# A two-layer graph block on 8 cores: another way to the first head's attention row, node degrees summed on ScalarE, idle products on TensorE, and new instruction orders

**Trace summary.** One profiled execution on the slowest core, in us unless ns is written; L12 is line 12 of the kernel. 1 busy time (PEld: TensorE's weight loads), 2 busy tenths in 40 slices (PEclk: granted clock), 3 DMA queues, 4 the chain that ended last, 5 costly groups with the idle time before them and its releaser, 6 DMA issues.

```text
span 202.2 us, 3729 instructions; the slowest of 8 cores (199.0 to 202.2 us)
## 1 busy us (share of the span) xinstructions
PE 184.4 (91%) x1256; PEld 165.9 (82%) x1256; DVE 147.7 (73%) x397; ACT 134.3 (66%) x277; POOL 101.6 (50%) x145
## 2 busy tenths in 40 slices
PE   0248988999999999999999999999999999999993
PEld 0135957869898898998989989899999997999792
DVE  4369999969889369286988785669764986896443
ACT  3065589967999999699599969461797357423300
POOL 7327049981576869468965676320662542132000
PEclk9999999999999999999999999999988999999998
DMA  4899530020000030011000000300000000000023
GB/s 127 242 244 268 135 132 0 23 84 3 0 0 0 5 94 10 5 51 53 3 0 0 0 3 0 107 0 3 0 0 0 3 0 0 3 0 2 3 96 111
DMA packets 8330, 9.16 MB, mean 45 GB/s; under 512 B 748, under 2 KB 7160, under 8 KB 8312
## 3 DMA queue, kind: packets, MB, share of 16 engines
q1 hardware_dynamic: 8312, 8.93, 14.5%
HBM read 7.88 MB, written 1.05 MB: 44 GB/s over the span
## 4 chain that ended last, share of the span: by engine, by line
PE 72%; DVE 13%; ACT 5%; DMA 5%; issue 4%; SPq 1%; ACTq 0%; DVEq 0%
PE bank L354 20%; PE bank L356 19%; PE bank L355 19%; PE bank L461 7%; DMA y<-L_gnn_W_heads 5%; DVE q L1162 4%; ACT p L809 2%; DVE pT_lo L1331 1%; DVE pT_lo L1204 1%; PE bank L382 1%; PE bank L570 1%; PE bank L560 1%; PE bank L470 1%; DVE Wh_lo L1223 1%; ACT p L786 1%
## 5 line engine op out<-in xcount | busy, mean ns | idle before, releaser
L1204 DVE TENSOR_TENSOR pT_lo<-bank,pT_hi 128x512 fp32r<-128x512 f32 x40 | 25.9, 684 | 16.3 <-ACT pT_hi L729 16.3
L809 ACT ACTIVATE p<-p,nm 128x512 f32<-128x512 f32 x40 | 28.5, 726 | 0.0
L1588 POOL TENSOR_SCALAR yb<-yb 128x512 f32<-128x512 f32 x20 | 12.8, 648 | 28.0 <-ACT yb L834 28.0
L1162 DVE CUSTOM_DVE_ANT_0 q<-mask,bank,some 128x512 f32<-128x512 bf16 x36 | 24.9, 744 | 1.7 <-issue 1.5
L354 PE MATMUL bank<-pT_hi,Wh_hi 128*128 128x512 f32 x64 | 25.6, 400 | 0.0
L356 PE MATMUL bank<-pT_hi,Wh_lo 128*128 128x512 f32 x64 | 25.0, 391 | 0.0
L355 PE MATMUL bank<-pT_lo,Wh_hi 128*128 128x512 f32 x64 | 25.0, 390 | 0.0
L729 ACT ACTIVATE pT_hi<-bank 128x512 fp32r<-128x512 f32 x40 | 21.6, 600 | 3.0 <-PE bank L461 2.1
L1593 POOL TENSOR_TENSOR h_lo<-yb,h_hi 128x512 fp32r<-128x512 f32 x14 | 17.9, 1299 | 9.0 <-ACT h_hi L729 9.0
L461 PE MATMUL bank<-ident,p 128*128 128x128 f32 x144 | 19.2, 274 | 0.6 <-DVE p L1200 0.5
L786 ACT ACTIVATE p<-q,f1col 128x512 f32<-128x512 f32 x28 | 18.3, 723 | 0.5 <-DVE g L1162 0.4
(11 more groups left out here) (219 smaller groups left out, 583.3 us busy)
## 6 DMA issues: line engine op xcount, KB each, us to landing
p<-adj SPq DMA_DIRECT2D x2, 512.0 KB, 10.5
xb<-x SPq DMA_DIRECT2D x2, 512.0 KB, 8.1
p<-L_gnn_W_out SPq DMA_DIRECT2D x1, 1024.0 KB, 17.0
xa<-x SPq DMA_DIRECT2D x2, 256.0 KB, 2.8
y<-L_gnn_W_heads SPq DMA_DIRECT2D x2, 256.0 KB, 10.4
yb<-L_gnn_W_heads SPq DMA_DIRECT2D x2, 256.0 KB, 12.1
xa<-adj_turned SPq DMA_DIRECT2D x1, 512.0 KB, 6.5
y<-adj_turned SPq DMA_DIRECT2D x1, 512.0 KB, 7.4
```

Source lines behind the costliest of these rows:

```text
L809: nc.scalar.activation(p[:, t, :], p[:, t, :], ACT.Exp, bias=nm[:, n % 2, t:t + 1], accum_out=rsum[:, t:t + 1]).then_inc(unit_exp, 1)
L1162: nc.vector.tensor_tensor_reduce(out=q[:, t, :], in0=mask[:, t, :], in1=psum("row", n)[:, :], scale=some[:, t:t + 1] if n else 1.0, scalar ...
L1204: tt(pT[1][:, jt, :], psum(tr_step(n), jt)[:, :], f32(pT[0][:, jt, :]), ALU.subtract).then_inc(probs_lo, 1)
```

**Timings so far.**

| what | value |
|---|---|
| time, median of 2 runs | 203.47 us (202.99 to 203.95) |
| the profiled execution: its time, and the span on its slowest core | 204.04 us, 202.2 us |
| spans of the 8 cores | 199.0 to 202.2 us |
| busy share of TensorE, VectorE, ScalarE, GpSimd | 91%, 73%, 66%, 50% |
| TensorE busy from 40 to 150 us | 109.61 of 110 us |
| TensorE waiting for the normalised nodes ahead of its first transposes | 6.1 us |
| first attention product of unit 0 starts | 34.89 us |
| the 32 degree products, first start to the next product's start | 145.24 to 148.84 us |
| TensorE's share of the chain that ended last | 72% |

**Task.**

```python
h = relu(layernorm(x))                       # x: 16 graphs x 512 nodes x 256
# layer 0: graph attention, 4 heads, then one output attention unit, FFN, layernorm
Wh   = h @ W[head];  f1 = Wh @ a1;  f2 = Wh @ a2
e    = leaky(f1[:, None] + f2[None, :], 0.01)
attn = softmax(where(adj > 0, e, -1e9))      # 512 x 512 per graph and head
hcat = concat over heads of elu(attn @ Wh)
out  = elu(same attention with W_out, a_out on hcat)
x    = x + layernorm(relu(out @ w1 + b1) @ w2 + b2 + out) * gamma + beta
# layer 1: messages
h    = relu(layernorm(x));  deg = adj.sum(axis=1)
x    = x + deg * (h @ Wi.T + b) + adj @ (h @ Wj.T)
```

**Patch.**

- The first head's row is no longer made as two rows, split and spread. `first_row` multiplies the broadcast weight column straight with the transposed nodes, six products of 512 columns, so that the row stands on all partitions at once. The column f1 comes from 24 products of 2 columns (`first_column`), in two halves.
- The degrees are summed by ScalarE: four copies of 128x512 adjacency entries with an accumulated sum, two early (`degrees(0)`) and two (`degrees(1)`) between the value copies and the probability copies of unit 0. The 32 products on TensorE go.
- Products whose results nobody reads: the 30 `wake` products become 19 ahead of the first transposes, 22 between the steps of unit 0, and 27 after unit 8 where the degrees stood.
- Head 1's projection of graph 0 gets banks of its own, which frees the bank order ahead of the first attention products.
- The low parts of unit 8's ELU move from GpSimd to VectorE, and the orders of all engines are rewritten in the first 45 us and in the last 60 us.

```diff
@@ TensorE: the first row and column @@
             def first_row():
                 pe.wait_ge(first_wa_set, 1)
-                to = bank("featrow", 0, first_lo, 1)
+                to = bank("row", 0, unit_masked, NT)
+                for k in range(KC):
+                    pe.wait_ge(hT_hi, k + 1)
+                    for part in Wa_first:
+                        mm(to[:, :], part[:, k, 1:2].broadcast_to([P, P]), hT[0][:, k, :], start=k == 0 and part is Wa_first[0], stop=False,
+                           skip_group_check=True)
                 for k in range(KC):
                     pe.wait_ge(hT_lo, k + 1)
-                    last = split3(to[0:2, :], cut(Wa_first, ALL, k), cut(hT, ALL, k), k == 0, k == KC - 1)
-                last.then_inc(first_psum, 1)
+                    last = mm(to[:, :], Wa_first[0][:, k, 1:2].broadcast_to([P, P]), hT[1][:, k, :], start=False, stop=k == KC - 1,
+                              skip_group_check=True)
+                last.then_inc(unit_row, 1)
+            def first_column(half):
+                pe.wait_ge(hT_lo, KC)
+                to = bank("firstcol", half, first_col_copied, half + 1)
+                for tt in range(2):
+                    for k in range(KC):
+                        last = split3(to[:, cols(tt, 2)], cut(hT, ALL, k, cols(2 * half + tt)), cut(Wa_first, ALL, k),
+                                      k == 0 and tt == 0, k == KC - 1)
                 last.then_inc(first_col_psum, 1)
...
+            def idle(to, count):
+                for _ in range(count):
+                    mm(to[:, 0:O], ident_r[:, :], avec[:, :], start=True, stop=True, skip_group_check=True)
...
@@ TensorE: the order @@
             spread_attention_vectors(1)
+            idle_first(9)
+            idle_first(10)
             make_hT(0)
...
             first_row()
-            wake(6)
+            first_column(0)
             project(0, 0, 0)
-            spread(0)
-            first_column()
+            first_column(1)
             project(0, 0, 1)
-            wake(7)
-            wake(8)
-            wake(9)
             project(0, 1, 0)
+            project(0, 1, 1)
             feature_rows(0)
+            idle_attention(5)
             transposes(0, 0)
-            project(0, 1, 1)
+            idle_attention(6)
             transposes(0, 1)
+            idle_attention(7)
             spread(1)
+            feature_columns(0)
+            idle_attention(4)
+            attention(0, 0)
             spread(2)
-            feature_columns(0)
-            attention(0, 0)
             make_hT(1)
...
             output_attention(8, 1)
-            degrees()
+            idle_output(14)
+            idle_output(13)
             ffn_up(0, 0)
@@ ScalarE @@
+            def degrees(half):
+
+                act.wait_ge(ld_adj[half], 16)
+                for t in (2 * half, 2 * half + 1):
+                    last = nc.scalar.activation(M[t // 2][:, cols(t % 2, 2), :].rearrange("p t o -> p (t o)"),
+                                                pp[1][:, t, :].bitcast(I32), ACT.Copy, accum_out=deg[:, t:t + 1])
+                last.then_inc(deg_made, 1)
...
             weights_hi(2)
+            degrees(0)
             weights_hi(3)
...
             values_hi(0, 0, 1)
-            feature_rows(0)
+            values_hi(0, 1, 0)
             prob_hi(0, 0)
             prob_hi(0, 1)
-            values_hi(0, 1, 0)
-            values_hi(0, 1, 1)
+            degrees(1)
             prob_hi(0, 2)
...
+            elu_exp(8, 1)
+            out_values(1, 0)
+            out_values(1, 1)
             leaky(9, (3,))
-            elu_exp(8, 1)
             elu_hi(8, 0)
@@ VectorE @@
             weigh(1)
+            masked(0, 0)
+            masked(0, 1)
+            rows_with_edges(0)
             weigh(2)
-            first_lo_row()
+            maximum(0, 0)
             weigh(3)
-            masked(0, 0)
-            rows_with_edges(0)
+            rows_with_edges(1)
             split_wa()
...
             elu(8, 1)
+            elu_lo(8, 0)
             maximum(9, 1)
             out_values_lo(1, 0)
             out_values_lo(1, 1)
             inverse(9, 0)
+            elu_lo(8, 1)
```

More of the change, by code:

```diff
@@ L54, in bank_of @@
         return 0
-    if step == "row" and n < 2:
-        return (4, 7)[n]
+    if step == "row" and n == 0:
+        return 4
+    if step == "proj" and n in (2, 3):
+        return (5, 7)[n - 2]
+    if step == "firstcol":
+        return TR[n]
     if step == "featrow":
@@ L60, in bank_of @@
         return LATE_BANKS[step][n]
-    return {"featcol": 0, "row": 3, "feat": 0, "deg": 1}.get(step, GA[n % 2])
+    return {"featcol": 0, "row": 3, "feat": 0, "idle": 1}.get(step, GA[n % 2])
 def gnn_kernel(nc, x, adj, adj_turned, W_heads, a_heads, W_out, a_out, w1, b1, w2, b2, ln_gamma, ln_beta, W_msg_turned, b_msg, out):
@@ L115, in gnn_kernel @@
         wa_f = sb("wa_f", [P, KC, 2 * H])
-        ones_r = sb("ones_r", [P, 2], F32R)
-        ones_f = sb("ones_f", [P, 2])
         q = sb("q", [P, NT, N])
@@ L158, in gnn_kernel @@
         first_wa_made, first_wa_step, first_wa_set = sem("first_wa_made"), sem("first_wa_step"), sem("first_wa_set")
-        first_psum, first_hi, first_lo = sem("first_psum"), sem("first_hi"), sem("first_lo")
         first_col_psum, first_col_copied = sem("first_col_psum"), sem("first_col_copied")
         adj_float, mask_made = sem("adj_float"), sem("mask_made")
-        deg_psum, deg_made = sem("deg_psum"), sem("deg_made")
+        deg_made = sem("deg_made")
         edge_max, some_made = sem("edge_max"), sem("some_made")
@@ L281, in f1_of, with proj @@
             return fo[:, :, 0] if u == OUT else f1col[:, b, :, u]
+        def proj(b, h, half):
+            return 2 + half if (b, h) == (0, 1) else half
         def head_count(b, h):
@@ L369, in spread_attention_vectors, with idle_first, idle_attention, idle_output @@
                 last.then_inc(avec_psum, 1)
-            def wake(count):
+            def idle(to, count):
+                for _ in range(count):
+                    mm(to[:, 0:O], ident_r[:, :], avec[:, :], start=True, stop=True, skip_group_check=True)
+            def idle_first(count):
                 pe.wait_ge(ids_round, 1)
-                pe.wait_ge(wa_made, 2 * KC)
-                for _ in range(count):
-                    mm(ps[OT[1]][:, 0:O], ident_r[:, :], avec[:, :], start=True, stop=True, skip_group_check=True)
+                pe.wait_ge(avec_made, 1)
+                idle(psum("proj", 0), count)
+            def idle_attention(count):
+                pe.wait_ge(unit_masked, NT)
+                idle(ps[OT[0]], count)
+            def idle_output(count):
+                idle(bank("idle", 0, unit_transposed, 1), count)
             def make_hT(b):
@@ L388, in first_row @@
                 pe.wait_ge(first_wa_set, 1)
-                to = bank("featrow", 0, first_lo, 1)
+                to = bank("row", 0, unit_masked, NT)
[4 more added lines that the diff above has]
+                           skip_group_check=True)
                 for k in range(KC):
                     pe.wait_ge(hT_lo, k + 1)
-                    last = split3(to[0:2, :], cut(Wa_first, ALL, k), cut(hT, ALL, k), k == 0, k == KC - 1)
-                last.then_inc(first_psum, 1)
[L395 to L400, removed]
-                              skip_group_check=True)
+                    last = mm(to[:, :], Wa_first[0][:, k, 1:2].broadcast_to([P, P]), hT[1][:, k, :], start=False, stop=k == KC - 1,
+                              skip_group_check=True)
+                last.then_inc(unit_row, 1)
[6 more added lines that the diff above has]
+                                      k == 0 and tt == 0, k == KC - 1)
                 last.then_inc(first_col_psum, 1)
@@ L433, in spread @@
                     last.then_inc(unit_row, 1)
[L434 to L437, removed]
                 else:
@@ L444, in project @@
                 pe.wait_ge(wp_lo, h + 1)
-                to = bank("proj", half, values_lo_made, 2 * head_count(b, h) + half + 1)
+                if (b, h) == (0, 1):
+                    pe.wait_ge(wa_made, 2 * KC * (1 + 2 * half))
+                to = bank("proj", proj(b, h, half), values_lo_made, 2 * head_count(b, h) + half + 1)
                 for tt in range(2):
@@ L477, in attention @@
                 if n == 0 and part == 0:
-                    pe.wait_ge(wa_made, 2 * KC)
+                    pe.wait_ge(unit_masked, NT)
+                    pe.wait_ge(values_lo_made, 2 * head_count(0, 1) + 1)
                 for jt in (2 * part, 2 * part + 1):
@@ L521, in out_project @@
                         pe.wait_ge(feat_lo, 1)
-                        pe.wait_ge(unit_masked, 2 * NT)
+                        pe.wait_ge(values_lo_made, 2 * head_count(0, 1) + 2)
                     for tt in range(2):
@@ L587, in gather @@
```

(113 more changed lines are left out.)

**Estimate beforehand.** TensorE was taken to bound the middle, leaving gains at the start and around the first output unit. Terms of 1.4, 1.0 and 0.2 us sum to 2.6 us, 203.47 to 200.9 us; predicted 200.8 us, between 198.7 and 203.2 us.

**After the run.** Run time went down by 1.2%.

The changed kernel took 201.62 us (median of 21 runs) against 203.96 us for the kernel before (median of 20 runs): a ratio of 0.9883, 95% interval 0.986 to 0.9906, or about 2.4 us less. The ratio compares fast runs alone; 6 of the 21 runs of the changed kernel were slow, with one or more cores at a lower clock.

A forecast was written before the change was run, and what follows sets the result against it.

The forecast's parts named there:

- The leaky step of the first unit 2.4 us earlier: Start, on VectorE: the row made without split and before the masks should bring unit 0's leaky step forward by about 2.4 us.
- Of that only 1.4 us kept: Start: nearly full VectorE, with the second graph's split nodes, and ScalarE, with two degree sums, leave 1.4 us of gain.
- The output stage, 1.0 us kept of 1.5 us: First output unit: full-width products hold TensorE's clock for some 17 feed-forward products, worth 1.5 us; 1.0 us kept.
- The wait for the ELU's low parts: First output unit: the second feed-forward half still waits for low parts near 150.9 us, so 1.0 of 1.5 us is kept.
- The late orders, 0.2 us of gain: Tail, where TensorE is full: the new orders there were priced at 0.2 us.
- The way to a slower kernel, by ScalarE's degree sums: Rival: degree sums delay unit 1's exponentials, TensorE stalls in the forties, clock falls; 204.5 us, no chance of its own.

**Why the prediction was right.**

The forecast was 200.8 us, a gain of 2.6 us; 201.62 us and a ratio of 0.9883 (0.986 to 0.9906) were measured, a gain of 2.4 us. The main cause is the front. Up to graph 1's first feature-row product it became 1.8 us shorter (29.23 to 27.45 us in the median of the cores, counted from the first node transpose; 1.4 us counted from graph 0's last normalised node tile), and it keeps this only because idle products hold TensorE's clock there: with those 41 products left out the kernel took 204.04 us, a ratio of 1.001 to the kernel before. The second part is the output stage, 0.83 us, by the same clock. That the sum came out so close is in part luck: a loss of 0.5 us was not foreseen, 0.2 us of expected gain did not come, and the front's gain hung on a clock that the forecast did not price there.

- **The leaky step of the first unit 2.4 us earlier.** Right: it moved by 2.50 us (10.38 to 7.88 us after the first node transpose). With unit 0's masks put back behind the weighings on VectorE, and the first value copy back ahead of the column copies on ScalarE, it stood at 9.49 us; so 1.6 us of it is this order, and 0.9 us goes with the rest of the change.
- **Of that only 1.4 us kept, because VectorE and ScalarE are nearly full there.** The size was near: 1.8 us was kept by one cut, 1.4 us by the other. The reason holds in part. 0.74 us was given back between the leaky step and graph 1's product, and both engines go through that stretch almost without a pause (VectorE 4.83 and 4.97 of 5 us busy from 25 to 30 and from 30 to 35 us, ScalarE 5.00 and 4.50). With the old order the leaky step moved back by 1.6 us and graph 1's product by only 0.92 us. But from 27.22 us on the chain of waits runs through TensorE's own list, idle products and all. On three cores that kept their clock with 22 of the idle products left out, the stretch took 19.23 to 19.28 us instead of 19.54 to 19.60 us; so about 0.3 us of what was given back is the price of these products.
- **What the prediction left out in the front: the clock.** It priced the idle products of the front at nothing. Without any of them TensorE was busy for 3.06 of 5 us from 25 to 30 us on one core, and the granted clock was 0.50, 1.2 GHz, in the next 5 us; all eight cores lost it somewhere between 27 and 38 us. The kernel before kept 1.00 in those stretches. It had 30 idle products of its own, and 12 products of a projection stood between unit 0's transposes. The change moved these ahead: from graph 0's first feature-row product to the first attention product TensorE of core 7 was busy for 6.55 of 7.66 us before, and for 7.32 of 8.11 us in the changed kernel, 22 idle products included. So the early chain is the cause of the gain, and the filled gaps are its condition.
- **The output stage, 1.0 us kept of 1.5 us.** Close: 0.83 us was measured. The reason given, that full-width products hold the clock where two-column products lose it, was the right one: with 32 two-column products in place of the 27 idle ones the clock fell to 0.50, the stretch went from 7.59 to 9.61 us and the kernel took 202.66 us. The wait for the ELU's low parts that the prediction set against it is there too, 0.49 and 0.52 us.
- **The late orders, 0.2 us of gain.** Wrong: from the last unit's first transpose to TensorE's last product it took 45.30 us instead of 45.25 us. There was next to no gap to close: on core 7 TensorE was busy for 44.49 of 45 us there before and for 44.67 us in the changed kernel.
- **A loss that was not foreseen.** Between graph 1's product and unit 8's attention the kernel lost 0.51 us. The row of unit 4 was moved ahead of two other steps and now waits 0.56 us for a low part, since it shares a bank with a projection issued shortly before. With that row back at its old place alone this part took 91.59 us instead of 92.22 us, counted from unit 1's first transpose.
- **The way to a slower kernel, by ScalarE's degree sums.** Not seen. The two late sums ran from 26.71 to 27.94 us on core 7, some 0.6 us each where 0.8 us was forecast. The clock stayed at 1.00 there, and unit 1's first transpose followed graph 1's product after 5.04 to 5.09 us, as before (5.04 to 5.06 us).
- **A risk that was not seen.** The new f1 column puts 24 products of two columns into the front, of the kind that the forecast held to lower the clock behind the degrees. On one core of the profiled execution the clock fell to 0.50 just behind the first 12 of them, from 16.6 to 26.8 us, and graph 1's product came after 32.76 us instead of 27.45 us. That these products are the cause was not tested.

**What to carry to other kernels.**

When a chain ahead of a full TensorE is shortened, look at the gaps in TensorE's own work behind it: here the granted clock of the next stretch decided whether the gain stayed, and products that nobody reads kept it, for 0.3 us of their own. Look also at every group of narrow products that the change puts in. A chain of waits that is cut at one engine was here paid back in part at the next full engine, so price it at the first instruction where TensorE is full again, not at the step that was moved. Before a step is moved ahead, see which buffer it shares with the steps now just before it.

**What the runs showed of the hardware.**

- TensorE can show 5.00 of 5 us busy while its granted clock is at 0.50: this happened during and behind 32 products of two columns with full weight loads, at the same place and in the same order in which 27 products of 256 columns left it at 1.00.
- The same instructions kept the clock on one core and lost it on another: without the 22 idle products the clock from 30 to 35 us was 0.58 on core 0 and 1.00 on core 3. Both began their node transposes at 9.71 us, and from 20 to 25 us, ahead of the fall, TensorE was busy for 4.51 us on core 0 and for 4.64 us on core 3. What made the difference is open.
